# Pixel-row loads issued from ScalarE's queue in place of SyncE's

### Which function is being tuned?

```python
x_0, x_05, x_1 = (x[:, :C0], x[:, C0:C - C0], x[:, C - C0:])       # x here is _gn(x)
x_0 = _group_conv(x_0, conv0_w[None] * Y0[..., None, None], conv0_b, 1)      # gated 3x3
Fre = _frft2d(x_05, _frft_mat(H, alpha), _frft_mat(W, alpha))
Mix = _group_conv(cat[Fre.real, Fre.imag], conv05_w[None] * Y[..., None, None], conv05_b, 0)
IFRFT = jnp.abs(_frft2d(Fre_out, _frft_mat(H, -alpha), _frft_mat(W, -alpha))) / (H * W)
fre = jnp.fft.rfft2(x_1)
x_1 = jnp.fft.irfft2(mixed fre)                                              # gated 1x1
out = conv2d(jnp.concatenate([x_0, IFRFT, x_1], axis=1), conv2_w, 3x3) + conv2_b
return x + out
```

### What does the change do?

The four loads of `x0raw` for steps `u` and `u + 1` are issued by ScalarE, right behind the normalisation of an odd step, and no longer by SyncE, where they stood behind the loads of planes in the even step that follows. The condition that they wait for, `x0_sb` at `done(u - 3)`, is the same. The loads for steps 0 and 2 stay with SyncE.

```diff
@@ sync, step(t)
                 if strip_loads:
                     load_mixed(u)
                     load_planes(u)
-                if k % 2 == 0 and t + 4 < STEPS:
-                    load_pixels(t + 4)
                 conj_ahead(t)
@@ scalar
+            def load_pixels(u):
+                n, s, _, k = place(u)
+                slot = k // 2
+                if u >= 4:
+                    act.wait_ge(x0_sb, done(u - 3))
+                r0 = s * ROWS
+                for r in range(4):
+                    p0 = 1 if s == 0 and r == 0 else 0
+                    p1 = 3 if s == S - 2 and r == 3 else 4
...
+                    act.dma_start(x0raw[slot][r * G:(r + 1) * G, p0:p1, :], src)\
+                      .then_inc(x0_in[slot], 16)
@@ scalar, step(t)
                 magnitudes(t, k)
                 if t < STEPS - 2:
                     normalise(*place(t + 2))
+                if k % 2 == 1 and t + 5 < STEPS:
+                    load_pixels(t + 5)
                 beside(2 * t + 1)
@@ scalar, ahead of the steps
             for u in range(2):
                 normalise(*place(u))
+            load_pixels(4)
```

More of the change, by code:

```diff
@@ L1193, in normalise @@
                 op.then_inc(x0_sb, 1)
+            def load_pixels(u):
[7 more added lines that the diff above has]
+                    p1 = 3 if s == S - 2 and r == 3 else 4
+                    if p1 - p0 == 4:
+                        odd = r // 2
+                        src = x[n, 0:G, bass.ds(r0 + (r - 1 - odd), 8), :]\
+                            .rearrange("c (p t) w -> c p t w", t=2)[:, :, odd, :]
+                    else:
+                        src = x[n, 0:G, bass.ds(r0 + (2 * p0 + r - 2), 6), :]\
+                            .rearrange("c (p t) w -> c p t w", t=2)[:, :, 1, :]
+                    act.dma_start(x0raw[slot][r * G:(r + 1) * G, p0:p1, :], src)\
+                      .then_inc(x0_in[slot], 16)
             def squares(b):
```

### Where does the old version spend its time?

How to read it: one execution, slowest core, us unless ns; L and a number is a source line. 1 busy time by engine, 2 the same in 40 slices (tenths; PEclk the granted TensorE clock), 3 DMA queues, 4 the chain that set the end, 5 groups by cost and what they waited for, 6 DMA issues and landing times. The chain is left out here.

```text
span 463.0 us, 15507 instructions; the slowest of 8 cores (450.6 to 463.0 us)
## 1 busy us (share of the span) xinstructions
PE 407.4 (88%) x5974; PEld 299.7 (65%) x5974; DVE 358.8 (77%) x1031; ACT 284.0 (61%) x612; POOL 157.6 (34%) x181
## 2 busy tenths in 40 slices
PE   0568996957969999999999999899999899999996
PEld 0457996944647767766666766456676566666675
DVE  4765789637969868778588988678888778888865
ACT  1325774664647566576668778477676677776711
POOL 1101233101413234343326335144354533533650
PEclk9997997987989999999999999899999999999999
DMA  7998899476697876979798999888999988999667
GB/s 201 235 241 240 244 271 285 135 209 183 145 212 181 180 175 139 235 164 227 193 231 192 239 214 216 192 193 220 219 220 229 224 227 207 221 244 221 145 137 196
DMA packets 88382, 95.87 MB, mean 207 GB/s; under 512 B 9384, under 2 KB 72694, under 8 KB 88310
## 3 DMA queue, kind: packets, MB, share of 16 engines
q1 hardware_dynamic: 84486, 83.03, 69.3%
q0 software_dynamic: 3824, 11.87, 15.1%
HBM read 69.04 MB, written 25.82 MB: 205 GB/s over the span
## 5 line engine op out<-in xcount | busy, mean ns | idle before, releaser
L958 PE MATMUL bank<-tb,u 96*32 96x256 f32 x3456 | 199.9, 379 | 1.8 <-issue 1.8
L958 PEld LDWEIGHTS bank<-tb,u 96*32 96x32 f32 x3456 | 129.0, 109 | 58.3 <-issue 3.1
L913 PE MATMUL bank<-arena,cur_w 128*32 128x256 f32 x768 | 98.9, 391 | 14.1 <-DVE arena L1925 10.0
L1408 POOL TENSOR_TENSOR arena<-arena 128x256 f32<-128x256 f32 x64 | 52.8, 825 | 159.2 <-ACT arena L1200 119.3
L913 PEld LDWEIGHTS bank<-arena,cur_w 128*32 128x32 f32 x768 | 50.1, 111 | 46.2 <-ACT arena L1191 12.7
L1200 ACT ACTIVATE arena<-bank 128x512 f32<-128x512 f32 x64 | 38.2, 597 | 64.2 <-PE bank L922 63.7
L922 PE MATMUL bank<-arena,cur_freq 101*32 101x256 f32 x512 | 70.1, 393 | 0.0
L1396 POOL TENSOR_TENSOR xlo<-arena,xhi 128x256 fp32r<-128x256 f32 x32 | 24.3, 761 | 119.7 <-ACT xhi L1119 53.3
L1246 ACT ACTIVATE dr<-bank,cur_bf 64x256 f32<-64x256 f32 x128 | 60.3, 471 | 2.7 <-PE bank L936 1.0
L1784 DVE SCALAR_TENSOR_TENSOR arena<-dr 96x256 f32<-96x256 f32 x65 | 34.2, 526 | 33.1 <-ACT dr L1255 32.4
L1255 ACT ACTIVATE dr<-arena 32x256 f32<-32x256 f32 x128 | 53.1, 414 | 9.3 <-POOL arena L1408 5.6
(11 more groups left out here) (204 smaller groups left out, 727.4 us busy)
## 6 DMA issues: line engine op xcount, KB each, us to landing
out<-arena SPq DMA_DIRECT2D x24, 384.0 KB, 4.2
arena<-in_x POOLq DMA_DIRECT2D x23, 384.0 KB, 6.4
planes<-turn_planes SPq DMA_DIRECT2D x32, 256.0 KB, 3.9
arena<-in_x SPq DMA_DIRECT2D x32, 256.0 KB, 4.9
arena<-planes SPq DMA_DIRECT2D x32, 256.0 KB
arena<-in_x SPq DMA_DIRECT2D x63, 128.0 KB, 4.6
arena<-in_x SPq DMA_DIRECT2D x124, 64.0 KB, 4.3
arena<-planes SPq DMA_DIRECT2D x62, 128.0 KB, 5.5
```

Of the source, the lines that this page charges most:

```text
L913: last = mm(ps_c0[2 * odd * G:(2 * odd + 1) * G, 0:2 * N], cur_w0[n % 2][:, dw, odd, :], here[:, :, dw:dw + N], start=(dw == 0), stop=(dw ...
L958: last = mm(bank[j * G:(j + 1) * G, w * 2 * N:(w + 1) * 2 * N], u2[:, m, dw, third * G:(third + 1) * G], tb[:, g % 2, m, 2 * quarter:2 * q ...
L1408: pool.tensor_tensor(sq[:, 0, :], sq[:, 0, :], sq[:, 1, :], ALU.add).then_inc(sum_sb, 1)
```

### How long did it take before?

| | |
|---|---|
| median of 3 runs (lowest, highest) | 462.93 us (462.55, 470.41) |
| the profiled execution's own time | 464.91 us |
| its span (slowest core, core 3) | 463.0 us |
| cores' spans | 450.6 to 463.0 us |
| mean granted TensorE clock of the cores | 0.966 to 0.980 |
| TensorE busy | 407.4 us (88%) |
| VectorE busy | 358.8 us (77%) |
| ScalarE busy | 284.0 us (61%) |
| GpSimd busy | 157.6 us (34%) |
| read and written in device memory | 69.04 and 25.82 MB, 205 GB/s over the span |

### Did it help?

New time over old: 1.0724, so slower.

| | before | changed |
|---|---|---|
| median | 462.76 us (4 runs) | 498.49 us (4 runs) |
| lowest, highest | 462.55, 470.41 | 495.6, 517.03 |
| ratio | | 1.0724, 95% interval 1.0668 to 1.078 |
| span of the slowest core in the profile | 463.0 us (core 3) | 493.8 us (core 2) |
| cores' spans | 450.6 to 463.0 | 478.2 to 493.8 |

The change makes the kernel slower by 7.2%, some 33 us. The ratios in this document leave disturbed executions out; medians and highest times still hold them. The spans of all eight cores grew, by 30.9 us on their mean, and the granted clock moved by about 1%.

A forecast was written before the change was run, and what follows sets the result against it. TensorE was taken as busiest, held up only by ScalarE emptying the banks. No gain from SyncE, and stalls in a quarter of 30 bursts plus later waits, about 5 us, gave 467.5 us, between 461.5 and 480 us.

The forecast's parts named there:

- SyncE's queue bounds nothing: SyncE's issue queue: it waited 40.3 us for TensorE's mixes, so taking four issues from it brings no gain.
- A burst costs ScalarE 2.0 us: ScalarE, every second step: four issues of 1.83 us plus some 0.2 us wait, about 60 us in 30 bursts.
- ScalarE's idle time, 2.1 us a pair of steps, takes up the burst: Ahead of ScalarE's squares: the burst just fits on average; squares start 0.9 us late, covered by TensorE's 1.34 us slack.
- Later waits (square roots, windows, folds) cost as much again: Behind the squares: later waits match the 0.7 us stalls met by a fifth to a third of bursts; about 5 us.
- It does not matter which step a burst stands in: Place of ScalarE's burst: the forecast said only that it falls ahead of one of two steps; no size for place.
- The pixel loads beside the planes' loads cost a little: DMA loads: pixel loads now run beside planes' loads, which can cost a little; their own landing has a step of room.
- The strongest way to the other side: ScalarE's slack used up by GpSimd wait and jitter: 0.6 us a pair, about 481 us; slower by over 2% 0.30.

### Why was the prediction wrong?

The prediction was 467.5 us, most likely no change beyond 2%; measured were 498.5 us, 7.2% more. The main cause of the loss is that ScalarE stands still while it issues a burst (the four loads of every second step), and what stands behind it cannot wait. Copies of 1.76 us on ScalarE in the same place, with every transfer left on SyncE, gave 4.2%, and copies of 2.59 us gave 5.4%. The mean over the cores of TensorE's idle time ahead of the first convolution follows the time from kernel to kernel. All but the first and the last of these are experiments; copies and small loads come on top of a kernel whose pixel loads are still SyncE's:

| kernel | burst, us | median span of the cores, us | idle ahead of the first convolution, us |
|---|---|---|---|
| before | none | 457.0 | 11.9 |
| four copies in even steps | 1.76 | 467.0 | 18.9 |
| the four loads on ScalarE, in even steps | 2.42, of which 0.95 beside nothing else | 468.2 | 18.9 |
| four copies in odd steps | 1.76 | 473.4 | 23.4 |
| four loads of 16 KB in odd steps | 2.20 | 480.2 | 28.9 |
| six copies in odd steps | 2.59 | 483.1 | 30.8 |
| changed kernel | 2.54 | 489.2 | 36.0 |

Step by step:

- **SyncE's queue bounds nothing, so no gain comes from relieving it.** Right, as far as the traces show. SyncE waited 40.3 us for TensorE's mixes before it could issue the strip loads; in the changed kernel it waited 113.2 us for the same.
- **A burst costs ScalarE 2.0 us, from one burst of 1.83 us and a median issue of 432 ns.** Too small. The bursts of the changed kernel took 2.54 us on the mean, up to 5.5. The trace of before had part of this in it: SyncE's own bursts of four took 2.07 to 2.33 us on the mean of each core, and its longest single issue on the slowest core 1589 ns. A median of single issues leaves out the tail, and a series of waits pays at least the mean. But 1.76 us of copies already cost 4.2%, so this size alone is not what failed.
- **ScalarE's idle time, 2.1 us a pair of steps, takes up the burst, and what is left over, 0.9 us, is covered by the 1.34 us that TensorE has until it needs the banks.** This is the step that failed. The prediction let a burst through to TensorE only in a quarter of the cases, and then with 0.7 us: 5 us in all, 0.2 us a burst. Copies of 1.76 us, less than the 2.0 us of the sum, cost 4.2% where the sum gave 1%. The 1.34 us were room on one of two ways to TensorE. On the other, late squares and late copies of the last convolution's halves mean late roots, late folds and windows on VectorE and late flips of the planes, and the mixes of every even step wait for the flips: 26.2 us of TensorE's idle time were put down to them in the changed kernel's slowest core, 10.0 us in that of before, and 10.8 us in the changed kernel to the emptying of the banks. The flips already ended some of TensorE's waits before, and in those steps there was no room.
- **Later waits (square roots, windows, folds) cost as much again, and the sum is 30 x 0.25 x 0.7, about 5 us.** The way that did the damage was named here, and then left out of the sum: doubled, as the words have it, the product is about 10 us. Even that is a third of what was lost, and the two parts were not alike: on the mean of the cores TensorE's waits for the flips grew by 19.0 us and its waits for the banks by 7.5.
- **It does not matter which step a burst stands in.** The prediction did not ask. The same 1.76 us of copies cost 1.8% behind the normalisation of an even step and 4.2% behind that of an odd one. The waits for the flips were nearly alike, 17.6 and 19.0 us on the mean of the cores; the 2.8 us of waits for the banks stood in the odd case alone. Of the 9.0 us between the mean spans of the two kernels, which ran on two chips, 4.5 are idle time ahead of the first convolution and 4.4 are TensorE being longer busy (409.5 and 405.1 us). Why the place has this effect is not shown.
- **The pixel loads beside the planes' loads cost a little.** Not borne out as a delay of the planes: VectorE's wait ahead of the flips fell from 6.4 to 0.5 us between 270 and 430 us, and four loads of 16 KB on ScalarE that moved no pixel load cost 4.4%. That the pixel rows' own landing had room is borne out: ScalarE waited 0.7 us ahead of its normalisations in that stretch.
- **The strongest way to the other side**, ScalarE's slack used up by its wait for GpSimd and by jitter, each pair of steps growing by 0.6 us to 481 us, had the right direction and half of the size: from 34 to 30 squares in 160 us is 4.71 to 5.33 us a step, 1.25 us a pair. Its reason was a smaller one: between 270 and 430 us ScalarE's wait for GpSimd ahead of the roots was 3.7 us before and 5.8 in the changed kernel.

Not all of the loss is idle time. On the mean of the cores the span grew by 30.9 us: 24.1 us ahead of the first convolution, and 6.1 us in which TensorE was longer busy with the same matmuls, at a granted clock of 0.956 to 0.973 where it had been 0.966 to 0.980.

What stays open: the changed kernel lost 7.0 to 7.2%, copies of about the same mean length 5.4%, with intervals that overlap. Bursts of 3 to 5.5 us, behind which TensorE waited for the banks four times as long as behind the others (0.58 and 0.15 us), may account for it, and so might something in the moved transfers; no run parts the two. Nor is it shown what the overlap is worth: with the four loads in even steps 0.95 of 2.42 us were left beside nothing else, and that kernel lost 2.2%, as copies of 1.76 us in the same steps, without overlap, lost 1.8%.

### What carries over to other kernels?

Before a transfer is moved to an engine that computes, take the mean of whole bursts with their tail as that engine's busy time, and set it against the shortest way from that place to the busiest engine, not against idle time summed over the profile. If there are several ways, follow each: here the one through VectorE had too little room. Which step a burst stands in can be worth more than its length: 1.76 us of work cost 1.8% in one place and 4.2% in the other, and 2.59 us in the costly place 5.4%. And see whether the wait in front of the transfer is for the engine's own last result: where it was, none of a burst ran beside the engine's work; where it was for an older one, 1.47 of 2.42 us did.

### What did the runs show of the hardware?

- Issue time went by the number of issues and hardly by their size: a median of 445 ns for loads of 16 KB in 32 pieces, 468 ns for 64 KB.
- The tail is long, on either engine: over the eight cores up to 2388 ns on SyncE before, 2969 ns on ScalarE in the changed kernel, and 3238 ns even for a load of 16 KB.
- Issues whose wait is already met ran beside ScalarE instructions in front of them: with the four loads in even steps one issue of 0.32 us lay inside a square root, and the next, of 0.53 us, beside the second root and the start of the normalisation.
- VectorE's flips were slower beside GpSimd's tensor instructions: in the changed kernel 1167 ns on the mean of the 76 that ran beside one, up to 1.8 us, and 698 ns on the mean of the 180 others.
